# The first layer norm of a decoder layer: centring moved into the q, k, v weight, its factor into the copy out of PSUM, and x loaded a second time, turned

**Profile.** How to read it: one execution, slowest core, us unless ns; L and a number is a source line. 1 busy time by engine, 2 the same in 40 slices (tenths; PEclk the granted TensorE clock), 3 DMA queues, 4 the chain that set the end, 5 groups by cost and what they waited for, 6 DMA issues and landing times.

```text
span 217.6 us, 3670 instructions
## 1 busy us (share of the span) xinstructions
PE 191.3 (88%) x1214; PEld 126.8 (58%) x1214; DVE 172.2 (79%) x352; ACT 108.3 (50%) x214; POOL 102.8 (47%) x175
## 2 busy tenths in 40 slices
PE   7668599999999999899499999958877899999974
PEld 2235455655665565568388888733525557666653
DVE  1778876688898767889849989998998899777680
ACT  3455567856856434421019900305154788565742
POOL 4353504406352226468699999940314615430420
PEclk9999969999999999999969999999999999999999
DMA  6999045391551600012203322300000000000002
GB/s 203 295 414 350 31 76 107 59 123 28 97 98 22 123 2 0 3 48 74 72 25 98 111 81 73 100 2 0 0 0 3 0 24 24 27 24 0 27 1 71
DMA packets 25377, 15.89 MB, mean 73 GB/s; under 512 B 16400, under 2 KB 24208, under 8 KB 25360
## 3 DMA queue, kind: packets, MB, share of 16 engines
q1 hardware_dynamic: 25216, 15.14, 26.0%
q10 hardware_dynamic: 144, 0.52, 0.9%
HBM read 10.68 MB, written 1.05 MB: 54 GB/s over the span
## 4 chain that ended last, share of the span: by engine, by line
PE 54%; DVE 31%; issue 6%; ACT 3%; POOL 3%; DMA 2%; DVEq 0%; POOLq 0%
PE ring L429 5%; PE ring L430 5%; PE ring L431 5%; PE ring L556 4%; PE pq_pproj L305 4%; PE pacc L380 4%; PE pacc L408 3%; DVE kv L1143 3%; DVE ham L1104 3%; PE ring L346 3%; PE ring L344 3%; DVE nmax L926 3%; PE ring L364 3%; PE ring L367 3%; DVE z L984 3%
## 5 line engine op out<-in xcount | busy, mean ns | idle before, releaser
L1265 POOL TENSOR_TENSOR kv<-vT,cT 128x512 f32<-128x512 f32 x32 | 34.2, 1071 | 0.0
L1342 POOL TENSOR_TENSOR hv<-pT,hrc 128x1024 f32<-128x1024 f32 x7 | 13.3, 1904 | 39.1 <-DVE htop L1124 39.1
L429 PE MATMUL ring<-kv,toep 128*128 128x256 f32 x64 | 20.3, 400 | 5.3 <-issue 2.8
L984 DVE TENSOR_TENSOR z<-ring,cT 128x512 f32<-128x512 f32 x32 | 21.8, 681 | 4.0 <-PE ring L431 3.8
L926 DVE TENSOR_REDUCE nmax<-ring 128x8 f32<-128x1024 f32 x16 | 19.6, 1223 | 4.3 <-PE ring L346 3.9
L986 DVE TENSOR_REDUCE oT<-z 128x64 f32<-128x512 f32 x32 | 22.0, 686 | 1.1
L430 PE MATMUL ring<-kv,toep 128*128 128x256 f32 x64 | 19.8, 393 | 0.0
L431 PE MATMUL ring<-kv,toep 128*128 128x256 f32 x64 | 19.5, 387 | 0.0
L695 ACT ACTIVATE pT<-ring 128x1024 f32<-128x1024 f32 x16 | 16.4, 1026 | 3.5 <-PE ring L367 3.5
L1117 DVE SCALAR_TENSOR_TENSOR pT<-ring,sw,pT 128x1024 f32<-128x1024 f32 x8 | 10.2, 1279 | 7.8 <-PE ring L556 6.5
L429 PEld LDWEIGHTS ring<-kv,toep 128*128 128x128 f32 x64 | 10.6, 193 | 9.9 <-issue 8.3
(11 more groups left out here) (185 smaller groups left out, 496.8 us busy)
## 6 DMA issues: line engine op xcount, KB each, us to landing
toep<-filt SPq DMA_DIRECT2D x32, 128.0 KB, 2.0
cT<-ctx_t SPq DMA_DIRECT2D x2, 512.0 KB, 8.5
w1f<-w1t SPq DMA_DIRECT2D x1, 1024.0 KB, 11.0
w2f<-w2t SPq DMA_DIRECT2D x1, 1024.0 KB, 13.1
w3f<-w3t SPq DMA_DIRECT2D x1, 1024.0 KB, 15.0
out<-res SPq DMA_DIRECT2D x8, 128.0 KB, 1.7
tab<-table ACTq DMA_DIRECT2D x1, 512.0 KB, 4.2
xs<-x SPq DMA_DIRECT2D x1, 512.0 KB, 6.4
```

The costliest lines, as they stand in the source:

```text
L429: mm(ring[:, slot, C:2 * C], toep[:, t % U, P:C], kvs[:, 0, :], start=True, stop=False)
L984: tt(zt, y, ci, ALU.mult).then_inc(sem("z_ready"), 1)
L1265: Q.tensor_tensor(kv[:, t % NSLOT, :, :, :], vi, cj, ALU.mult).then_inc(sem("kv_ready"), 1)
L1342: Q.tensor_tensor(split(hv[:, u, :], NF), split(hid[:, u, :], NF), over(hrc[:, u, :], QG), ALU.mult)\
```

**Starting point.**

| what | us |
|---|---|
| median of 3 runs (lowest, highest) | 221.32 (219.32, 222.76) |
| time of the profiled execution | 219.77 |
| its span | 217.6 |
| busy in the span: PE, DVE, ACT, POOL | 191.3, 172.2, 108.3, 102.8 |
| PE busy in 45.00 to 54.00 of the span (granted clock 1.00) | 9.00 |
| PE busy in 63.00 to 71.20 (granted clock 1.00) | 7.88 |
| PE busy in 23.00 to 25.00 (granted clock 1.00) | 0.35 |
| PE busy in 27.00 to 29.00 (granted clock 0.54) | 2.00 |

**Computes.**

```python
def _layernorm(x, axis=-1, eps=1e-05):
    m = jnp.mean(x, axis=axis, keepdims=True)
    v = jnp.var(x, axis=axis, keepdims=True)
    return (x - m) / jnp.sqrt(v + eps)

x = x + attn(_layernorm(x), Wq, Wk, Wv, Wo)       # 16 heads of 16, 4 kv heads, rope, alibi, causal softmax
x = x + xattn(_layernorm(x), k, skip, ctx, ctx)   # gated long convolution over the positions
x = x + ffn(_layernorm(x), w1, w2, w3)            # quantised to 8 bits, sign weights, width 1024

# in attn:
q, k, v = x @ Wq, x @ Wk, x @ Wv                  # 256 x 256, 256 x 64, 256 x 64
```

**Patch.** The mean of each column of the q, k, v weight is formed by a product with a constant matrix (`weight_means`) and taken off the weight in place (`centre_weights`); x itself comes from memory a second time with channels on the partitions (`xT`, which lies in the buffer that the convolution uses later) and is multiplied as it is. The copy of the product out of PSUM multiplies each row by its factor `rs1`. `xn`, `norm1`, the turn `t_x` and its copies `e_x` and `x_out` are gone. The lists of the engines in the prologue are reordered, the statistics of sequences 4 to 7 among them.

```diff
         res = sb("res", [P, 2, C])
         wabs = hhi[:, :, :, :].rearrange("p u k t -> p (u k t)")
 
+        xT = kv[:, :, :, :, :].rearrange("p s m j i -> p (s m j i)").rearrange("p (k b t) -> p k b t", k=CK, b=B)
+
         ident = tab[:, T_ID:T_ID + P]
 
 
...
 
         @block.sync
         def _(sp):
+            def load_turned(n, seqs):
+                sp.dma_start(xT[:, :, seqs, :].rearrange("p k b t -> p k (b t)"),
+                             x_t[:, seqs.start * P:seqs.stop * P].rearrange("(k p) n -> p k n", p=P)).then_inc(sem(f"xT_in{n}"), 16)
+
+            sp.dma_start(wqkv_s[:, :, :], wqkv.rearrange("(k p) n -> p k n", p=P)).then_inc(sem("wqkv_in"), 16)
             sp.dma_start(xs[:, 0, :], x[0, :, :]).then_inc(sem("x_in0"), 16)
-            sp.dma_start(wqkv_s[:, :, :], wqkv.rearrange("(k p) n -> p k n", p=P)).then_inc(sem("wqkv_in"), 16)
+            load_turned(0, slice(0, 2))
             sp.dma_start(xs[:, 1, :], x[1, :, :]).then_inc(sem("x_in1"), 16)
+            load_turned(1, slice(2, 4))
             sp.dma_start(xs[:, 2:4, :], x[2:4, :, :].rearrange("b p c -> p b c")).then_inc(sem("x_in2"), 16)
+            load_turned(2, slice(4, B))
             sp.dma_start(xs[:, 4:B, :], x[4:B, :, :].rearrange("b p c -> p b c")).then_inc(sem("x_in3"), 16)
             sp.dma_start(wo_s[:, :, :], wo.rearrange("(k p) n -> p k n", p=P)).then_inc(sem("wo_in"), 16)
             sp.dma_start(skip_b[:, :], skip.rearrange("(o d) -> o d", o=1).broadcast_to([P, P])).then_inc(sem("skip_in"), 16)
...
         def _(pe):
             mm, tr = nc.tensor.matmul, nc.tensor.transpose
 
-            def t_x(b):
-                u = b % 2
-                pe.wait_ge(sem("xn_ready"), b + 1)
+            def weight_means():
+                pe.wait_ge(sem("mean_c_ready"), 1)
+                pe.wait_ge(sem("wqkv_in"), 16)
+                for k in range(CK):
+                    last = mm(ring[:, 0, 0:QKVW], mean_c[:, :], wqkv_s[:, k, :], start=(k == 0), stop=(k == CK - 1))
+                last.then_inc(sem("wmean_ps"), 1)
+
+            owner = []
+
+            def pt_owner(name, value):
+                owner[:] = [(name, value)]
+
+            def pt_free(e):
+                for name, value in owner:
+                    e.wait_ge(sem(name), value)
+
+            def qkv(b):
+                if b in (0, 2, 4):
+                    pe.wait_ge(sem(f"xT_in{b // 2}"), 16)
+                if b == 0:
+                    pe.wait_ge(sem("wqkv_ready"), 1)
                 if b >= 5:
                     pe.wait_ge(sem("raw_ready"), b)
                 elif b >= 2:
                     pe.wait_ge(sem("raw_ready"), b - 1)
                 for k in range(CK):
-                    last = tr(qkv_bank(b)[:, k * P:(k + 1) * P], xn[:, u, k * P:(k + 1) * P], ident)
-                last.then_inc(sem("xnT_ps"), 1)
-
-            owner = []
-
-            def pt_owner(name, value):
-                owner[:] = [(name, value)]
-
-            def pt_free(e):
-                for name, value in owner:
-                    e.wait_ge(sem(name), value)
-
-            def qkv(b):
-                u = b % 2
-                pe.wait_ge(sem("xnT_ready"), b + 1)
-                if b == 0:
-                    pe.wait_ge(sem("wqkv_in"), 16)
-                for k in range(CK):
-                    last = mm(qkv_bank(b)[:, 0:QKVW], xnT[:, u, k, :], wqkv_s[:, k, :], start=(k == 0), stop=(k == CK - 1))
+                    last = mm(qkv_bank(b)[:, 0:QKVW], xT[:, k, b, :], wqkv_s[:, k, :], start=(k == 0), stop=(k == CK - 1))
                 last.then_inc(sem("qkv_ps"), 1)
 
             def t_q(b, r):
...
 
             pe.wait_ge(sem("blank_ready"), 1)
             keep_warm(ring[:, 0, :], 12)
+            weight_means()
+            qkv(0)
+            qkv(1)
             pe.wait_ge(sem("table_in"), 16)
-
-            t_x(0)
-            qkv(0)
-            t_x(1)
-            qkv(1)
-            t_x(2)
             qkv(2)
-            t_x(3)
+            qkv(3)
             t_q(0, 0)
             t_k(0)
             t_q(0, 1)
             scores(0, 0)
             scores(0, 1)
-            qkv(3)
             t_m(0, 0)
             scores_t(0, 0)
             t_q(1, 0)
             t_k(1)
-            t_x(4)
             t_q(1, 1)
             for s in range(1, B):
                 scores(s, 0)
...
                 scores(s, 1)
                 values(s - 1)
                 at_step(t_v, s - 3)
-                at_step(t_x, s + 4)
             t_m(B - 1, 1)
             t_p(B - 2)
             scores_t(B - 1, 1)
...
             copy = nc.scalar.copy
             act.dma_start(tab[:, :], table).then_inc(sem("table_in"), 16)
 
-            def e_x(b):
-                u = b % 2
-                act.wait_ge(sem("xnT_ps"), b + 1)
-                if b >= 2:
-                    act.wait_ge(sem("qkv_ps"), b - 1)
-                copy(xnT[:, u, :, :].rearrange("p k t -> p (k t)"), qkv_bank(b)[:, 0:C]).then_inc(sem("xnT_ready"), 1)
-
             def e_qkv(b):
                 u = b % 2
                 act.wait_ge(sem("qkv_ps"), b + 1)
                 if b >= 2:
                     act.wait_ge(sem("rot_ready"), b - 1)
                     act.wait_ge(sem("vaug_ready"), b - 1)
-                copy(raw[:, u, :], qkv_bank(b)[:, 0:QKVW]).then_inc(sem("raw_ready"), 1)
+                act.wait_ge(sem("rs1_ready"), stats_group(b) + 1)
+                nc.scalar.activation(raw[:, u, :], qkv_bank(b)[:, 0:QKVW], ACT.Copy, scale=rs1[:, b:b + 1])\
+                    .then_inc(sem("raw_ready"), 1)
 
             def hi_parts(b):
                 u = b % 2
...
                 copy(qk[u][:, :, PARTS * HD:STK], aug)
             copy(mask_bf[:, :], tab[:, T_MASK:T_MASK + P]).then_inc(sem("consts_ready"), 1)
             copy(sel_bf[:, :, :], over(tab[:, T_SEL:T_SEL + HH], P)).then_inc(sem("consts_ready"), 1)
-            e_x(0)
             e_qkv(0)
-            e_x(1)
+            e_qkv(1)
             hi_parts(0)
-            e_qkv(1)
+            e_qkv(2)
             mids(0)
-            e_qkv(2)
+            hi_parts(1)
             e_k(0)
-            hi_parts(1)
+            e_qkv(3)
+            mids(1)
             hi_parts(2)
             e_m(0, 0)
-            e_qkv(3)
-            mids(1)
             exps(0, 0)
             e_k(1)
             mids(2)
-            e_x(4)
             for s in range(1, B):
                 e_m(s - 1, 1)
                 at_step(hi_parts, s + 2)
...
                 wait("mv1_ready", seqs.stop)
                 ts(ve1[:, seqs], mv1[:, seqs, 1], LN_EPS, None, ALU.add).then_inc(sem("ve1_ready"), 1)
 
-            def x_out(b):
-                u = b % 2
-                wait("xnT_ps", b + 1)
-                wait("qkv_ps", b - 1)
-                V.tensor_copy(xnT[:, u, :, :].rearrange("p k t -> p (k t)"), qkv_bank(b)[:, 0:C]).then_inc(sem("xnT_ready"), 1)
-
-            def norm1(b):
-                u = b % 2
-                wait("rs1_ready", stats_group(b) + 1)
-                if b >= 2:
-                    wait("xnT_ps", b - 1)
-                ts(xn[:, u, :], xs[:, b, :], mv1[:, b, 0:1], rs1[:, b:b + 1], ALU.subtract, ALU.mult)\
-                    .then_inc(sem("xn_ready"), 1)
+            def centre_weights():
+                wait("wmean_ps", 1)
+                tt(wqkv_s[:, :, :], wqkv_s[:, :, :],
+                   ring[:, 0, 0:QKVW].rearrange("p (o n) -> p o n", o=1).broadcast_to([P, CK, QKVW]), ALU.subtract)\
+                    .then_inc(sem("wqkv_ready"), 1)
 
             def first_cosines(b):
                 wait("raw_ready", b + 1)
...
 
             V.memset(blank[:, :], 0.0).then_inc(sem("blank_ready"), 1)
             stats1(0)
-            norm1(0)
+            centre_weights()
             stats1(1)
             wait("table_in", 16)
             V.tensor_copy(ident_bf[:, :], ident).then_inc(sem("ident_ready"), 1)
-            norm1(1)
+            first_cosines(0)
             stats1_of(2, 3)
             moments1(2)
-            stats1_of(4, 5)
-            first_cosines(0)
-            norm1(2)
             rope(0)
-            x_out(2)
-            norm1(3)
+            first_cosines(1)
             rests(0)
-            first_cosines(1)
-            x_out(3)
+            rope(1)
             lows(0)
-            rope(1)
             e_q(0, 0)
-            stats1_of(6, 7)
             e_q(0, 1)
+            rests(1)
             rope(2)
             maxima(0, 0)
-            rests(1)
-            moments1(3)
+            lows(1)
             maxima(0, 1)
-            lows(1)
-            norm1(4)
             e_q(1, 0)
             rests(2)
             e_q(1, 1)
-            norm1(5)
             rope(3)
+            stats1_of(4, 5, 6, 7)
+            moments1(3)
             lows(2)
             for s in range(1, B):
                 maxima(s, 0)
                 at_step(normalise, s - 2)
                 at_step(moments2, s - 3)
                 at_step(rests, s + 2)
```

(25 more changed lines are left out.)

**Estimate beforehand.** The prologue was taken as bound by a chain through all engines to the first scores, steps 1 to 4 by TensorE. 221.3 + 2.3 - 1.1 gave about 222.5 us; predicted 222.3, range 219.2 to 225.0.

**Outcome.** Change in run time: +1.3%.

The changed kernel takes 223.97 us (median; 221.85 to 226.26) against 221.34 us: the ratio is 1.0126, with a 95% interval of 1.0065 to 1.0186. It is slower by about 2.8 us by the ratio (1.26% of 221.3), by 2.6 us between the medians. The ratio compares the fast executions alone, while the median of the changed kernel also counts one slow execution (226.26).

A forecast was written before the change was run, and what follows sets the result against it.

The forecast's parts named there:

- The main cause: Prologue: VectorE's later statistics (about 0.75 us), moments (about 0.5) and GpSimd's 0.71 us factor stand ahead of the sine terms.
- The step on the centring: Start of the prologue: weight means 1.56 us, centring about 1.0; first projection near 9.2 instead of 8.09, raw 1.2 later.
- The step on rope 0: Prologue: the sum of rope 0, before at 12.05 us, comes near 15, 3 us late.
- the give-back: Up to the scores of sequence 1: early third and fourth projections, removed turns and copies return about 1 us.
- the price of the later statistics: Ahead of the maxima of sequence 1: statistics of sequences 4 to 7, 1.5 us with 0.5 of moments; about 2.3 lost there.
- The step on the turns: Steps, TensorE's full stretch: three turns vanish, two products of 0.2 to 0.3 us each, some 0.35 a step, 1.1 back.
- The way to the other side: Before 27 us: early projections close the thin stretch, half-speed scores are saved, 1.7 us; with shorter statistics wait, 219.5 us.

The follow-up runs named there:

- the first four experiments: Changed kernel with statistics of sequences 2 and 3 early, of 4 to 7 early, both early, or no centring: 1.0008, 1.0026, 0.9941, 1.0068 of the kernel before.

**Why the prediction was right in direction and short in size.**

The forecast was 222.3 us, about 1 us more than before, with 219.2 to 225.0 as its range; measured were 223.97 us, 2.6 us more than before by the medians and 2.8 by the ratio.

**The main cause, as forecast, is where the layer norm's statistics now stand in VectorE's list, not the new way of computing.** With all of the new computation kept and only these statistics put at earlier places in that list, the kernel took 219.32 us, 0.9941 of the kernel before (0.9895 to 0.9987), where the change as made took 1.0126. By the ratios these places thus cost 1.85%, some 4.1 us (3.1 us between the two profiled spans, 220.0 and 216.9), and the rest of the change gains about 1.3 us. The harm is done at two places:

- Statistics and moments of sequences 2 and 3 stand behind the first cosines. GpSimd needs them for a factor that stands ahead of the sine terms of sequence 0 in its own list, so it idled 2.60 us, the last 1.69 of it with the operands of the sine terms ready. Moving these two entries alone brought rope 0, the sum of the sine and cosine terms of sequence 0, from 14.35 to 12.38 us and the kernel to 1.0008 of the time before. The Trainium skill ("Perfetto Trace Analysis", Tensor Engine Instruction) calls the queues of ScalarE, VectorE and GpSimd strict FIFOs; the trace agrees, with those 1.69 us.
- Statistics and moments of sequences 4 to 7 (1.40 us and about 0.5 us) stand ahead of the maxima of the scores of sequence 1, for which TensorE idled 2.20 us. Moved into a wait of VectorE at 12.7 us, they left 0.41 us of that idle time, and the kernel took 1.0026 of the time before.

**The step on the centring** was that the first product would start near 9.2 us and `raw`, its copy out of PSUM, come 1.2 us later than before. The product started at 8.73 and `raw` came 0.6 us later. The warming products ended 0.2 us earlier than taken (6.31), and the product of the means took 1.45 us and the subtraction 0.95, where 1.56 and 1.0 were estimated. Without the centring altogether the kernel took 222.01 us, 1.0068 of the time before: it costs about 1.3 us, and is not the main cause, since the kernel without it was still slower than before.

**The step on rope 0** was a delay of 3 us. It was 2.30: the centring's term was 0.6 us too large and passes through.

**The step that failed on size is the give-back**, with the price of the later statistics behind it. The early projections and removed turns were to return about 1 us between rope 0 and the scores of sequence 1. They returned 0.2: rope 0 was 2.30 us late, these scores 2.11 (29.29 against 27.18). Some 2 us did come back, but 1.85 us had been lost on the way, for the maxima of sequence 0 were 4.15 us late (23.45 against 19.30). These are lines of the kernel before:

```profile
16.20 0.62 PE L319 MATMUL pq_pproj<-ident_bf,qk 128*102 128x128 bf16 x8 [1.43 <-DVE qk L909]
...
17.61 0.65 PE L319 MATMUL pq_pproj<-ident_bf,qk 128*102 128x128 bf16 x8 [0.56 <-DVE qkT L917]
...
19.30 1.22 DVE L926 TENSOR_REDUCE nmax<-ring 128x8 f32<-128x1024 f32 x1
...
27.18 0.62 PE L344 MATMUL ring<-mask_bf,ident_bf 128*128 128x512 bf16 x1
...
31.37 0.22 PE L354 MATMUL pt<-ident_bf,nm_parts 128*128 128x128 bf16 x1
```

What was overlooked is the idle stretch that the late rope opens on TensorE: it waited 4.84 us for the bf16 parts of q and k of sequence 0, the granted clock was 0.50 from 17 to 23 us, and two turns of q took 1.06 and 1.09 us instead of 0.62 and 0.65. With products of zeros put into that wait the clock stayed at 1.00, and the way from the first turn to the maxima of sequence 0 took 3.50 us instead of 4.47 (3.10 in the kernel before), so about 1 us of the 1.85 is the clock's. Another 0.48 us was lost ahead of the first turn, where VectorE's `lows` took 0.90 and 0.54 us against 0.73 and 0.25; GpSimd's terms of the next sequences ran beside them, a likely reason that no experiment shows. The Trainium skill ("TensorE: Matmul & The Clock Gate", What's actually happening) knows two states, 1.2 and 2.4 GHz; the trace agrees, with stretches at 0.50 and at 1.00.

Behind these scores the statistics of sequences 4 to 7 had to be paid. The forecast of 2.3 us of loss when TensorE takes up the maxima of sequence 1 leaves only 0.3 us for them (3 less 1 is 2), although it priced them at 2.0 itself. TensorE took up these maxima 3.07 us late (34.44 against 31.37), 0.96 us more than the scores were. Part of the nearness to 2.3 is luck: the 0.7 us too many at rope 0 made up for about half of what these two terms lacked.

**The step on the turns** was 0.35 us in each of three steps, 1.1 us in all. Measured were 0.22, 0.21 and 0.21, 0.64 us in all: the product `values` (probabilities times v) was 3.14 us late for sequence 0 and 2.50 for sequence 3. The forecast counted two rows of 0.2 to 0.3 us each with their gap; in the full queue the pair took 0.21 us off the period, less than a single row's mean of 292 ns.

**The way to the other side**, that the early projections would close the thin stretch before 27 us, keep the clock from falling and save 1.7 us, did not come about, since another thin stretch opened earlier. TensorE had no product from about 14.1 to 18.98 us, and the granted clock fell there (0.81 from 15 to 17 us). With 20 products of zeros in that gap it fell at 25.9 us instead, and the kernel took 1.0128 of the time before, as without them, although its profiled execution had the mean granted clock of the kernel before (0.985 against 0.984): the half-speed stretch is not the cause of the loss.

The sum by these measured terms: 3.1 us late when the steps begin, 0.64 us back, 2.5 us at the end, beside 2.4 us between the spans and 2.8 us by the ratio. The difference of 1 us between what the ratios (4.1) and the profiled spans (3.1) give for the places in the list stays open. A span is that of a single execution, and spans of the kernel before alone went from 216.6 to over 219 us.

**What to carry to other kernels.**

When work is taken off an engine in a pipeline of in-order lists, ask where the entries that stay now stand. Here 0.75 us of statistics, placed behind other work in VectorE's list, held up GpSimd and the whole chain behind it by 2 us, and with less total work the kernel was slower. Such a place shows as idle time of an engine that has ready work in its list behind an instruction that still waits. Move the entry that this instruction waits for into a wait of its own engine before judging the new computation. Of an instruction removed from a full queue, count the change of the period (0.21 us here), not the duration of its rows (two of 0.29 us).

**What the runs showed of the hardware.**

Filling a thin stretch of TensorE with products of zeros kept the granted clock at 1.00 there, but the next stretch with little work (PE busy 0.28 us from 23 to 25) was followed by a fall to 0.50 at 25.9 us: keeping the clock up at one place of a prologue gave nothing at its end. The same kernel is granted different clocks in different executions, and its span goes with them: beside the first four experiments, five executions of the kernel before with a mean granted clock of 0.991 or 0.992 spanned 216.6 to 217.0 us, and twelve with 0.977 spanned 218.1 to 219.7. A difference of 1 us between two single spans therefore says little.

GpSimd's two sine terms took 1.00 us at 13.24, while VectorE waited, and 1.30 us (start 14.98) when VectorE's first cosines, which read two operands, ran from 14.94 beside them:

```profile
14.94 0.49 DVE L868 TENSOR_TENSOR rot_a<-raw,tab 128x320 f32<-128x320 f32 x1
14.98 1.30 POOL L1211 TENSOR_TENSOR rot_b<-raw,tab 128x160 f32<-128x160 f32 x2 [0.57 <-DVE rot L880]
```

The Trainium skill ("GPSIMD Engine Reference", Specifications) says that GpSimd shares its ports to SBUF with VectorE and contends with VectorE's instructions of two SBUF inputs; the two rows agree, with 0.30 us more.
